# ScalarE's order in the layer norm stage, and the order of the small loads, in an eight-core transformer layer

## The diff under test

ScalarE computes 1/sigma of tile 1 right behind tile 0's evictions, and in the loop that of tile n+2 behind the evictions of tile n+1, ahead of V's eviction of n. The identity gets a semaphore of its own and is the only small load issued at the start. The rotary tables are loaded behind the 14th store of V, the other constants behind the 16th store of K; GpSimd, TensorE, ScalarE and VectorE each wait for these constants ahead of their first use.

```diff
--- before.py
+++ after.py
@@ -37,7 +37,7 @@
 REG = 18 * KB
 
 SEM_NAMES = [
-    "const_in", "tab_in", "ring0", "ring1", "ring2", "wv0", "wv1", "wv2", "wv3",
+    "iden_in", "const_in", "tab_in", "ring0", "ring1", "ring2", "wv0", "wv1", "wv2", "wv3",
     "dv_bn", "ac_rstd", "dv_norm", "pe_tr", "ac_xev", "pe_v", "ac_v", "v_out0", "v_out1", "v_out2",
     "pe_k", "dv_kr", "k_out0", "k_out1", "k_out2", "dv_xs",
     "raw0", "raw1", "dv_ws", "pe_prod", "ac_e", "dv_c",
@@ -330,6 +330,7 @@
                         for p0, n in EARLY[s + 1]:
                             h_load(k, p0, n)
 
+            eng.wait_ge(S["const_in"], 80)
             for h in range(NH):
                 for g in range(2):
                     for jp in pairs(g):
@@ -349,11 +350,7 @@
 
         @block.sync
         def _(eng):
-            for dst, src in ((iden_t[:], iden_in), (mask_t[:], masks), (ones_t[:], ones_in),
-                             (sgT_t[:], sgT), (suT_t[:], suT), (sdT_t[:], sdT)):
-                eng.dma_start(dst, src).then_inc(S["const_in"], 16)
-            eng.dma_start(own_cs[:], tab_own).then_inc(S["tab_in"], 16)
-            eng.dma_start(oth_cs, tab_oth).then_inc(S["tab_in"], 16)
+            eng.dma_start(iden_t[:], iden_in).then_inc(S["iden_in"], 16)
 
             def v_store(i):
                 half, n = i // 16, i % 16
@@ -366,10 +363,17 @@
                 eng.wait_ge(S["dv_kr"], 4 * (i + 1))
                 eng.dma_start(k_hbm[i // 4, :, grp * 512:(grp + 1) * 512], tail(4 + i % 3)).then_inc(k_out[i % 3], 16)
 
-            for i in range(16):
+            for i in range(14):
+                v_store(i)
+            eng.dma_start(own_cs[:], tab_own).then_inc(S["tab_in"], 16)
+            eng.dma_start(oth_cs, tab_oth).then_inc(S["tab_in"], 16)
+            for i in range(14, 16):
                 v_store(i)
             for i in range(16):
                 k_store(i)
+            for dst, src in ((mask_t[:], masks), (ones_t[:], ones_in),
+                             (sgT_t[:], sgT), (suT_t[:], suT), (sdT_t[:], sdT)):
+                eng.dma_start(dst, src).then_inc(S["const_in"], 16)
             for i in range(16, 32):
                 v_store(i)
             for i in range(16, 32):
@@ -455,7 +459,7 @@
 
         @block.tensor
         def _(eng):
-            eng.wait_ge(S["const_in"], 96)
+            eng.wait_ge(S["iden_in"], 16)
 
             def transposes(n):
                 eng.wait_ge(S["dv_norm"], n + 1)
@@ -636,10 +641,12 @@
 
             rstd(0)
             x_evict(0)
+            rstd(1)
             for n in range(16):
                 if n + 1 < 16:
-                    rstd(n + 1)
                     x_evict(n + 1)
+                if n + 2 < 16:
+                    rstd(n + 2)
                 v_evict(n)
             for i in range(16, 32):
                 v_evict(i)
```

## The computation

```python
xn = layernorm(x)                                  # x: (4, 2048, 4096) f32, no affine part
q, k = rope(xn @ Wq), rope(xn @ Wk)                # 32 query heads, 8 key/value heads of 128
v = xn @ Wv
s = softmax(causal(q @ k.T / sqrt(128))) @ v @ Wo
g = silu(xn @ w_gate.T * s_gate)                   # weights int32, inner size 11008
f = (g * (xn @ w_up.T * s_up)) @ w_down.T * s_down
return x + s * silu(f)
```

## The kernel as it stood

| what | value |
|---|---|
| time, median of 2 runs | 5602.64 us (5521.11 to 5684.18) |
| profiled execution, its own time | 5008.99 us |
| its span, slowest core (6) of 8 | 5007.1 us (others from 4939.9) |
| TensorE busy | 4812.5 us, 96% |
| VectorE / ScalarE / GpSimd busy | 58% / 18% / 7% |
| TensorE busy, tenths, slices 1 to 4 of 40 | 5 7 9 9 |
| granted clock, tenths, slices 1 to 4 | 8 7 9 9 |
| weight load of `wg` (4 MB read, 2 MB written), issue to landing | 15.8 us |

### One profiled run, no edit

The page is one execution under the profiler, slowest core; times in us unless marked ns, Lnnn a source line. Parts: engine busy times, 40 slices in busy tenths (PEclk is TensorE's granted clock), DMA queues, the critical chain, the costliest instruction groups (busy, mean ns, idle before and its releaser), DMA issues.

```text
span 5007.1 us, 62947 instructions; the slowest of 8 cores (4939.9 to 5007.1 us)
## 1 busy us (share of the span) xinstructions
PE 4812.5 (96%) x22446; PEld 2231.7 (45%) x22896; DVE 2904.2 (58%) x3846; ACT 916.2 (18%) x1361; POOL 333.5 (7%) x530
## 2 busy tenths in 40 slices
PE   5799999999999999999999999999999999999999
PEld 2444444444444444444444444444444444554444
DVE  4420577865555555555555555455757776777666
ACT  2300000011111111111111111221111124776000
POOL 0000000000000000000000000001010001443000
PEclk8799989999999999999999999999999999999999
DMA  7441355655555555555555556658786775111886
GB/s 128 83 85 28 59 95 101 111 105 107 107 102 112 105 109 107 99 111 105 113 106 100 109 105 164 166 116 212 153 218 149 170 171 118 47 39 39 194 197 166
DMA packets 163422, 589.70 MB, mean 118 GB/s; under 512 B 29840, under 2 KB 88976, under 8 KB 135728
## 3 DMA queue, kind: packets, MB, share of 16 engines
q0 software_dynamic: 41344, 410.67, 45.6%
q1 hardware_dynamic: 121776, 174.99, 10.5%
HBM read 850.24 MB, written 106.56 MB: 191 GB/s over the span
## 4 chain that ended last, share of the span: by engine, by line
PE 91%; DMA 4%; ACT 2%; DVE 1%; issue 1%; POOL 0%; ACTq 0%; DVEq 0%; POOLq 0%; SPq 0%
PE PS L532 76%; PE PS L482 5%; PE PS L493 4%; DMA RAW<-wd 2%; PE PS L597 2%; PE PS L574 2%; PE PS L596 2%; ACT RG L717 2%; DMA SUMS<-x_tiles 1%; DMA RG<-h_hbm 1%; PE PS L468 1%; DVE SUMS L743 0%; DVE SUMS L945 0%; ACT RG L629 0%; DMA p_hbm<-RAW 0%
## 5 line engine op out<-in xcount | busy, mean ns | idle before, releaser
L532 PE MATMUL PS<-RG,SUMS 128*128 128x512 bf16 x12623 | 2830.1, 382 | 60.6 <-DVE SUMS L782 23.9
L532 PEld LDWEIGHTS PS<-RG,SUMS 128*128 128x128 bf16 x12880 | 1267.9, 98 | 1594.6 <-issue 139.3
L532 PE MATMUL PS<-RG,RAW 128*128 128x512 bf16 x5048 | 1143.4, 381 | 10.1 <-DVE RG L804 4.5
L532 PEld LDWEIGHTS PS<-RG,RAW 128*128 128x128 bf16 x5152 | 506.2, 98 | 619.3 <-issue 31.4
L782 DVE TENSOR_TENSOR SUMS<-RAW 128x2048 bf16<-128x2048 bf16 (+2 forms) x182 | 200.4, 1101 | 481.9 <-DMA RAW<-wg 208.8
L890 DVE TENSOR_TENSOR EA<-PS,EA 128x512 f32<-128x512 f32 x182 | 125.6, 690 | 483.6 <-ACT EA L676 483.5
L672 ACT ACTIVATE EA<-PS 128x512 f32<-128x512 f32 x182 | 108.3, 595 | 1524.9 <-PE PS L532 1524.5
L894 DVE TENSOR_TENSOR EA<-EA 128x512 f32<-128x512 f32 x182 | 125.8, 691 | 387.9 <-ACT EA L678 387.9
L717 ACT ACTIVATE RG<-PS 128x1024 bf16<-128x1024 f32 (+3 forms) x384 | 304.9, 809 | 98.0 <-PE PS L574 93.6
L676 ACT ACTIVATE EA<-PS 128x512 f32<-128x512 f32 x182 | 108.7, 597 | 976.5 <-PE PS L532 966.1
L945 DVE RECIPROCAL SUMS<-PS 128x512 f32<-128x512 f32 x64 | 214.7, 3355 | 112.1 <-PE PS L597 111.4
(11 more groups left out here) (81 smaller groups left out, 2781.3 us busy)
## 6 DMA issues: line engine op xcount, KB each, us to landing
RAW<-wg POOLq DMA_DIRECT2D x43, 2048.0 KB, 15.8
RAW<-wu POOLq DMA_DIRECT2D x43, 2048.0 KB, 15.9
RAW<-wd POOLq DMA_DIRECT2D x48, 1408.0 KB, 11.9
h_hbm<-RG SPq DMA_DIRECT2D x43, 896.0 KB, 4.3
RAW<-wq POOLq DMA_DIRECT2D x16, 2048.0 KB, 15.9
p_hbm<-RAW SPq DMA_DIRECT2D x64, 512.0 KB, 3.1
RAW<-wo POOLq DMA_DIRECT2D x16, 2048.0 KB, 14.8
RAW<-p_hbm SPq DMA_DIRECT2D x48, 512.0 KB, 4.2
```

The lines of the kernel that those rows point to most:

```text
L532: mm = eng.matmul(bank((7 * J + k) % 8), lhs[:, c * 128:(c + 1) * 128], opnd(k, u), start=(c == 0), stop=(c == nchunk(J) - 1))
```

## On the chip

The kernel now needs 1.5% less time.

| | kernel before | changed kernel |
|---|---|---|
| median | 5036.83 us (10 runs, 4977.49 to 5684.18) | 4940.87 us (11 runs, 4910.89 to 5342.76) |
| ratio | 1 | 0.9851, 95% interval 0.9799 to 0.9902 |
| profiled execution, its own time | 5008.99 us | 4940.87 us |
| its slowest core | 6, 5007.1 us | 3, 4939.3 us |
| mean granted clock of that core | 0.977 | 0.985 |

The change makes the kernel 1.5% faster, some 75 us of 5037. The median of before is over 10 runs; the two that stood behind the 5602.64 us were the two highest of them. In some runs the cores of one die show a lower granted clock and take some per cent longer, whatever the kernel, and every ratio here counts only the runs without that, unlike the medians above (in the experiments 7 of 13 of the kernel before, 2 of 6 with the order alone, 6 of 10 with the loads alone).

What follows compares the result with a forecast made beforehand. The prediction took TensorE to bound the kernel (96% busy), but not its first stage. Gains of 37.6 us from waits and 5 us from clock made 43 us off 5602.64: 5560 us, range 5450 to 5650.

Steps and rivals of the forecast that it cites:

- level: Whole kernel: starting time 5602.64 us, with two timed runs 3% apart; forecast 5560 us, from 5450 to 5650.
- clock term: First stage: matmuls right after a gap run at half rate; without gaps 0 to 12 us return, say 5.
- mechanism: First stage hand-over: 1/sigma ahead of V's eviction hides normalization under V's matmuls; gap 2.84 to 0.25 us, 13 waits, 37.6 us.
- the reads keep up: First stage loads: a 2 MB tile takes about 8 us to read against some 11 us a tile.
- The tables and constants: nothing either way: Small loads at the start: moved to where their users come tens of microseconds later, with no gain or loss.
- the 12 us earlier first transposes win nothing: Start: loading identity alone ends the wait until 33.69 us, gaining nothing, since the third tile's data lands at 54.63 us.
- The slower outcome: First stage: denser work lowers granted clock 0.79 to 0.6, V rows and transposes grow about 58 us, 5624 us; slower: 0.07.

## Review

### Why the prediction was wrong in its level and its clock term, and right in its mechanism

The main cause of the measured outcome: ScalarE's new order takes the normalization out of the hand-over between V's matmuls and the next transposes. With that order alone the kernel took 0.9887 of the time before (0.9863 to 0.9910); with the whole change 0.9851 (0.9799 to 0.9902). On cores that ran undisturbed, the first K matmul, which follows the first stage, started 58 us earlier with the whole change: 38 us from the idle gaps, 16 us from the granted clock that fell behind them, 4 us from an earlier load.

- **The mechanism held.** The forecast was that TensorE's 2.84 us of idle time a tile disappears because 1/sigma is ready ahead of V's eviction. It did, 13 times, 36.9 us by the trace of before and 38 us by the runs; the forecast had 37.6. (By its own words 0.25 us of issue was to stay in each gap, 3 us in all, which its sum did not take off.) That the reads keep up held too: at a period of 9.3 us VectorE waited for a load only at the first and at the third tile.
- **The term of the clock was too small: this is the step of the sum that failed.** The forecast gave "0 to 12 us, say 5" to matmuls that run at half rate behind a gap. It measured 16 us, above even the upper bound. The term was not worked out from rows, and these had it: behind a gap the 32 transposes and V's 32 matmuls took 10.5 to 10.8 us together instead of 9.5. In some tiles the loss lay in the transposes (up to 3.57 us instead of 2.6), in others in V (up to 7.92 us instead of 6.92). The 0.79 from which the forecast started is that of core 6, where V's matmuls also came 260 ns apart instead of 216 for part of the stage; cores 0 to 3 had 0.86 to 0.89 from 100 us on, and only that much is the gaps'. With the kernel before and its gap filled by ten useless products a tile, the normalization still awaited in every tile, the granted clock rose from 0.86 to 0.89 to 1.00 and the stage became 15 us shorter. The Trainium skill, "TensorE: Matmul & The Clock Gate", Part 1, says that the gate follows how busy TensorE has been, with 1.2 and 2.4 GHz as its levels, and gives 426.7 and 215.7 ns as start to start of 512 columns at these. The trace agrees: 0.43 us behind the gap and 6.92 us / 32 = 0.216 us otherwise.
- **"The tables and constants: nothing either way" was off by 3 to 4 us.** The third x tile landed at 50.7 us instead of 54.7 us with the whole change, and at 52.1 us with the small loads moved and ScalarE's old order. The likely reason is that 1.2 MB of tables and constants no longer go ahead of it or beside it (estimate: 14 MB of x and V weights land in some 48 us, so 1.2 MB is about 4 us); no run separates this from the earlier start of the transposes, which came with it. The forecast gave this traffic no cost. The Trainium skill, "DMA: Bandwidth & Descriptors", section "Issuing engines are not separate DMA queues", says that DMAs of SyncE and GpSimd run on the same 16 engines and interleave; the shift of the landing agrees. With the small loads moved and nothing else the ratio is 0.9986 (0.9967 to 1.0005), too little for the time to show. That the 12 us earlier first transposes win nothing was forecast rightly: the chain waits for the third tile's load.
- **The slower outcome did not come.** It needed the granted clock to fall from 0.79 to 0.6 under denser work; it rose to 1.00.
- **The absolute time missed its range by the level it started from, and this is the larger failed step.** The forecast of 5560 us and the range of 5450 to 5650 us hang on the 5602.64 us of two runs, though the profiled execution took 5008.99 us. Over ten runs the kernel before has a median of 5036.83 us. The step that failed is to take the level from two runs 3% apart that the profiled execution contradicted; as a ratio the forecast was 0.992 against 0.985 measured, outside the interval by 0.002. Of the 32 us between the 43 forecast and the 75 measured, 11 are the clock's, 4 the load's, and 17 do not come from this stage.

What stays open: the ratio of the whole change, 0.9851, is 75 us, and the stage accounts for 58 us. The interval (49 to 101 us) holds 58, and the two halves of the change, measured one by one, multiply to 0.9873, 64 us. The record points to the level of the kernel before rather than to the change: the runs that the ratio counts have a median of some 4936 us for the changed kernel, which puts the kernel before at some 5010 us, while it had 4972.93 us by the same count when it was timed again beside the experiments. The fastest core of each of these runs, which an uneven clock touches least, took 4945 us (median) in that second set and 4884 us with the whole change: 61 us less, near the stage's 58. In the first profile of before, cores 4 to 7 started K only at 265.3 to 270.4 us, at granted clocks down to 0.69; no run here tells whether gaps make that likelier.

### What to carry to other kernels

When an engine that works in program order evicts one product and also computes a small input of the next, put the small input first: here two activations of 0.20 us, moved ahead of a 0.60 us eviction, took VectorE's 1.35 us and its hand-overs out of every tile. Price an idle gap of TensorE as the gap plus what follows at half rate, in whichever operation that falls; here 2.84 us of gap cost 4.1 us a tile (54 us over 13 tiles). And where the timed runs and the profiled execution disagree by a tenth, forecast the ratio first, and hold the absolute level loosely.

### What the runs showed of the hardware

TensorE's granted clock fell behind idle gaps of 2.84 us and did not behind gaps of 0.72 us or less in the same loop: 0.86 to 0.89 over the stage with the former, 1.00 with the latter. It is thus possible for ten useless 128x512 products a tile (2.2 us) to shorten a stage by 15 us. What a gap costs does not show in one operation alone: on core 1 before, V took 6.96 us in a tile whose transposes took 3.54 us, and 7.92 us in one whose transposes ran at full rate but for the last eight. The clock did not fall at every gap: in one tile of that core, right behind such a gap, the transposes took 0.61 us for the last eight and V 6.92 us, all at full rate.
